# Eight-expert decoder on one core: combining, convolution and attention in one stage, K and V made beside the convolution

**Trace summary.** The page is one execution under the profiler, slowest core; times in us unless marked ns, Lnnn a source line. Parts: engine busy times, 40 slices in busy tenths (PEclk is TensorE's granted clock), DMA queues, the critical chain, the costliest instruction groups (busy, mean ns, idle before and its releaser), DMA issues. The chain is left out here.

```text
span 724.9 us, 11209 instructions
## 1 busy us (share of the span) xinstructions
PE 547.5 (76%) x3380; PEld 404.8 (56%) x3380; DVE 393.1 (54%) x1223; ACT 280.7 (39%) x653; POOL 184.6 (25%) x180
## 2 busy tenths in 40 slices
PE   3698899555409994068737999999985699999980
PEld 1376585554308884056624666676863366666650
DVE  6357878794614332853253436655636455555545
ACT  2818473823215662000013154435342155545540
POOL 1211405343444554011131000030421412332230
PEclk9659958856559998579977699989896699999995
DMA  9900002100022322373011000100030211111106
GB/s 288 253 1 1 1 0 74 38 12 18 26 74 71 84 79 68 93 299 161 0 31 39 5 30 1 31 30 1 31 96 15 73 34 45 46 40 43 45 26 174
DMA packets 45039, 44.88 MB, mean 62 GB/s; under 512 B 8141, under 2 KB 40031, under 8 KB 44255
## 3 DMA queue, kind: packets, MB, share of 16 engines
q1 hardware_dynamic: 34903, 31.14, 14.4%
q0 software_dynamic: 4544, 9.35, 4.0%
q10 hardware_dynamic: 5536, 3.68, 1.8%
HBM read 31.77 MB, written 12.38 MB: 61 GB/s over the span
## 5 line engine op out<-in xcount | busy, mean ns | idle before, releaser
L2513 POOL DMA_INDIRECT slot_rows<-xat_xn_all,xat_slot_i x32 | 31.0, 970 | 156.0 <-DVE xat_slot_i L2344 147.4
L2519 POOL DMA_INDIRECT outputs<-xat_xn,xat_kT x39 | 37.7, 967 | 96.4 <-DVE xat_xn L2481 96.4
L2160 ACT ACTIVATE xat_prob<-psum 128x512 f32<-128x512 f32 x64 | 32.8, 602 | 58.7 <-PE psum L1923 58.7
L1393 POOL DMA_INDIRECT outputs<-first_o,first_power x39 | 37.3, 957 | 39.3 <-DVE first_o L1317 39.3
L2274 DVE TENSOR_REDUCE conv_idft<-psum 128x4 f32<-128x1024 f32 x32 | 37.5, 1211 | 15.7 <-PE psum L1892 15.4
L2470 DVE TENSOR_SCALAR xat_prob<-psum 128x512 f32<-128x512 f32 x39 | 26.9, 691 | 28.7 <-PE psum L2092 28.6
L2236 ACT ACTIVATE xat_prob<-xat_prob 128x512 f32<-128x512 f32 x39 | 24.6, 630 | 45.2 <-DVE xat_prob L2470 45.2
L2106 PE MATMUL psum<-ffn_down,xat_prob 128*128 x312 | 41.4, 276 | 0.6 <-DVE xat_xn L2481 0.6
L2475 DVE TENSOR_TENSOR xat_prob<-xat_prob,psum 128x512 f32<-128x512 f32 x39 | 26.8, 686 | 27.1 <-ACT xat_prob L2236 27.1
L2092 PE MATMUL psum<-ffn_up,xat_rowT 128*128 x78 | 40.9, 607 | 0.0
L2093 PE MATMUL psum<-ffn_up,xat_rowT 128*128 x78 | 40.3, 598 | 0.0
(11 more groups left out here) (397 smaller groups left out, 1368.1 us busy)
## 6 DMA issues: line engine op xcount, KB each, us to landing
ffn_up<-in_ffn_up SPq DMA_DIRECT2D x1, 4096.0 KB, 13.9
first_power<-slot_rows SPq DMA_DIRECT2D x39, 64.5 KB, 1.8
xat_kT<-slot_rows SPq DMA_DIRECT2D x39, 64.5 KB, 1.8
dep_ctx<-in_ctx SPq DMA_DIRECT2D x1, 2048.0 KB, 9.8
ffn_down<-in_ffn_down SPq DMA_DIRECT2D x1, 2048.0 KB, 17.0
conv_dft<-in_ctxT SPq DMA_DIRECT2D x4, 512.0 KB, 3.9
ffn_up<-in_ffn_up SPq DMA_DIRECT2D x1, 1408.0 KB
x<-in_x SPq DMA_DIRECT2D x4, 256.0 KB, 4.4
```

The source lines that it names most:

```text
L1393: pool.indirect_dma_start(out=outputs_d, out_offset=bass.IndirectOffsetOnAxis(ap=row[:, n % ROW_LANES, D:D + 1].bitcast(U32), axis=0), in_ ...
L2160: act.activation(prob[:, s, hd, :, :], bank[RING[n % 4]].rearrange("p (a t) -> p a t", a=2), ACT.Exp, scale=XD ** -0.5).then_inc(probs_rea ...
L2513: pool.indirect_dma_start(out=rows_d, out_offset=bass.IndirectOffsetOnAxis(ap=slot_i[:, k, t:t + 1], axis=0), in_=xn_all[:, k, t, :], in_o ...
L2519: pool.indirect_dma_start(out=outputs_d, out_offset=bass.IndirectOffsetOnAxis(ap=row[:, n % ROW_LANES, D:D + 1].bitcast(U32), axis=0), in_ ...
```

**Old kernel.**

- median of 3 runs: 734.47 us (727.80 to 738.99)
- the profiled execution: 727.01 us, span 724.9 us
- granted TensorE clock, mean of the span: 0.83
- TensorE busy: 547.5 us, 76% of the span
- VectorE / ScalarE / GpSimd busy: 54% / 39% / 25%
- chain of waits: share of TensorE / VectorE / DMA: 35% / 7% / 2%

**Task.**

```python
# ... layer 0: retention, depooling, router and top-2 of 8 experts; its last step is
# x += w0 * expert_out0 + w1 * expert_out1          (combining)

xn = layernorm(x)
u  = xn @ Win.T + bin                                # layer 1: long convolution over the 256 tokens
y  = irfft(rfft(u, 512) * rfft(kernel, 512))[:256] + Dp * u
x  = x + y @ Wout.T + bout

xn   = layernorm(x)                                  # layer 1: attention on the context, 8 heads of 16
K, V = split(ctx @ W_src.T + b_src)                  # K and V do not depend on x
Q    = xn @ W_tgt.T + b_tgt
att  = softmax(mask(Q K^T / 4)) V
x    = x + concat(xn, att) @ W_out.T + b_out

# ... layer 1: shared expert, router and top-2 of 8 experts
```

**Change tried.** The three stages become two: `conv_layer` and the combining move into the block of attention and second experts (`conv_to_experts_layer`). K and V of all four pairs are made on TensorE between the steps of the convolution, through banks 6 and 7, and kept in four-deep buffers; the attention's loop makes no K or V. ScalarE, not VectorE, normalises for the convolution, and GpSimd adds `bout`; the combining, the statistics and the moments go pair by pair on VectorE. SyncE's clearing goes: TensorE and VectorE clear the first stage's semaphores at its end, half each. The loads for K and V, the context of each pair, the key mask and the rest of the expert outputs are issued at the new stage's start, the second experts' weights behind them.

Core of the diff (buffers, semaphores, renamed indices and removed helpers left out):

```diff
+            for stage in core.stage[0::2]:
+                pe.sem_clear(stage)
...
-            for t in range(NT):
-                if t % PAIR == 0:
-                    vec.wait_ge(got_loaded[t // PAIR], 16 * K)
-                for k in range(K):
-                    if k:
-                        vec.wait_ge(combined, K * t + k)
-                    vec.scalar_tensor_tensor(out=x[:, t, :], in0=got[:, t, k, :], scalar=weight[:, t, k:k + 1],
-                                             in1=x[:, t, :], op0=ALU.mult, op1=ALU.add).then_inc(combined, 1)
-                if t % PAIR == PAIR - 1:
-                    vec.wait_ge(combined, K * (t + 1))
-                    tile_stats(core, vec, t // PAIR)
+            for stage in core.stage[1::2]:
+                vec.sem_clear(stage)
...
-            core.clear_last_layer(sp)
+            def load_ctx(i):
+                sp.dma_start(ctxT[i], core.arg["ctxT"].rearrange("(a p) t -> p a t", p=P)[:, :, part(i, WIDE)]
+                             ).then_inc(ctx_loaded[i], 16)
+            core.load(sp, "kv")
+            load_ctx(0)
             sp.dma_start(mask_row[:, :], core.arg["xat_pick"]).then_inc(mask_loaded, 16)
+            core.load(sp, "qmask")
+            for i in range(1, PAIRS):
+                core.load_outputs(sp, 0, i)
+                load_ctx(i)
+            core.load(sp, "xat")
             sp.dma_start(gather[:, :, :], core.arg["gather"].rearrange("p (c n) -> p c n", c=8)).then_inc(consts_loaded, 16)
             sp.dma_start(spread[:, :, :], core.arg["spread"].rearrange("p (c n) -> p c n", c=8)).then_inc(consts_loaded, 16)
-            for i in range(PAIRS):
-                if i:
-                    sp.wait_ge(v_ready, i)
-                sp.dma_start(ctxT[:, :, :], core.arg["ctxT"].rearrange("(a p) t -> p a t", p=P)[:, :, i * WIDE:(i + 1) * WIDE]
-                             ).then_inc(ctx_loaded, 16)
+            core.load(sp, "ffn1")
...
             def make_k(i, g):
                 if g == 0:
-                    pe.wait_ge(ctx_loaded, 16 * i + 16)
+                    pe.wait_ge(ctx_loaded[i], 16)
+                    pe.wait_ge(masks_set, 2)
+                    wait_tiles(pe, v_copied, i)
+                else:
+                    wait_tiles(pe, k_copied, 2 * i)
                 for a in range(2):
-                    pe.matmul(bank[1 + g], wk[:, a, part(g)], ctxT[:, a, :], start=(a == 0), stop=False)
-                pe.matmul(bank[1 + g], pick_b[:, :], kmask_b[:, part(i, WIDE)], start=False, stop=True).then_inc(k_ready, 1)
+                    pe.matmul(bank[6 + g], wk[:, a, part(g)], ctxT[i][:, a, :], start=(a == 0), stop=False)
+                pe.matmul(bank[6 + g], pick_b[:, :], kmask_b[:, part(i, WIDE)], start=False, stop=True).then_inc(k_ready, 1)
...
-            fold_bias()
-            turn_x(0)
-            pe.wait_ge(masks_set, 2)
             make_k(0, 0)
             make_k(0, 1)
-            make_q(0, 0)
-            make_q(0, 1)
             make_v(0)
+            make_k(1, 0)
+            make_k(1, 1)
+            turn_conv(0)
+            make_u(0)
+            make_v(1)
+            transform(0)
+            for i in range(PAIRS):
+                if i + 1 < PAIRS:
+                    turn_conv(i + 1)
+                    make_u(i + 1)
+                if i == 0:
+                    make_k(2, 0)
+                    make_k(2, 1)
+                elif i == 1:
+                    make_v(2)
+                    make_k(3, 0)
+                elif i == 2:
+                    make_k(3, 1)
+                    make_v(3)
+                else:
+                    turn_x(0)
+                transform_back(i)
+                if i + 1 < PAIRS:
+                    transform(i + 1)
+                else:
+                    make_q(0, 0)
+                    make_q(0, 1)
+                    fold_bias()
+                finish_conv(i)
             for i in range(PAIRS):
...
-                    make_k(i + 1, 0)
...
-                    make_k(i + 1, 1)
...
-                if i + 1 < PAIRS:
-                    make_v(i + 1)
...
+            copy_k(0, 0)
+            copy_k(0, 1)
+            normalise_conv(0)
+            copy_v(0)
+            copy_k(1, 0)
+            copy_k(1, 1)
+            copy_cxT(0)
+            normalise_conv(1)
+            copy_v(1)
+            copy_cxT(1)
+            copy_k(2, 0)
+            copy_k(2, 1)
+            copy_yT(0)
+            normalise_conv(2)
+            copy_cxT(2)
+            copy_v(2)
+            copy_k(3, 0)
+            copy_yT(1)
+            normalise_conv(3)
+            copy_cxT(3)
+            copy_k(3, 1)
+            copy_v(3)
+            copy_yT(2)
             normalise(0)
             copy_xT(0)
-            copy_k(0, 0)
-            copy_k(0, 1)
-            copy_v(0)
+            copy_yT(3)
+            core.wait_loaded(act, "ffn1")
...
+            def combine(i):
+                tiles = range(PAIR * i, PAIR * (i + 1))
+                vec.wait_ge(core.got_loaded[i], 16 * K)
+                for k in range(K):
+                    for t in tiles:
+                        steps.done(vec.scalar_tensor_tensor(out=x[:, t, :], in0=core.got[:, t, k, :],
+                                                            scalar=core.first_weight[:, t, k:k + 1], in1=x[:, t, :],
+                                                            op0=ALU.mult, op1=ALU.add))
+                    steps.wait()
+                for t in tiles:
+                    steps.done(vec.bn_stats(core.raw[:, t, :], x[:, t, :]))
+                steps.wait()
+            def conv_moments(i):
+                pair_moments(core, vec, steps, part(i, PAIR), cst, cless, False, cmoments_ready)
...
+            combine(0)
+            conv_moments(0)
+            combine(1)
+            copy_u(0)
+            conv_moments(1)
+            products(0)
+            combine(2)
+            copy_u(1)
+            conv_moments(2)
+            products(1)
+            add_conv(0)
+            combine(3)
+            copy_u(2)
+            conv_moments(3)
+            products(2)
+            add_conv(1)
+            copy_u(3)
+            add_conv(2)
+            pair_moments(core, vec, steps, slice(0, PAIR * last), st, less, False, moments_ready)
+            products(3)
             core.wait_loaded(vec, "xat")
...
+            pool.memset(v[:, 0, :, :, :], 1.0).then_inc(v_set, 1)
+            pool.wait_ge(mask_loaded, 16)
+            pool.tensor_copy(pick_b[:, :], mask_row[:, :]).then_inc(masks_set, 1)
+            core.wait_loaded(pool, "qmask")
+            pool.tensor_scalar(kmask_b, qmask[0:1, :], 0.0, MASKED, ALU.is_equal, ALU.mult).then_inc(masks_set, 1)
+            for i in range(1, PAIRS):
+                pool.memset(v[:, i, :, :, :], 1.0).then_inc(v_set, 1)
+            for i in range(PAIRS):
+                pool.wait_ge(cxn_ready, 4 * i + 4)
+                at = part(i, PAIR)
+                pool.tensor_tensor(x[:, at, :], x[:, at, :], core.conv["bout"][:, :].unsqueeze(1).to_broadcast([P, PAIR, D]),
+                                   ALU.add).then_inc(x_biased, 1)
+                wait_tiles(pool, yT_ready, i)
+                for half, op in ((0, ALU.subtract), (1, ALU.add)):
+                    pool.wait_ge(products_ready, 4 * i + 2 * half + 2)
+                    pool.tensor_tensor(spec[:, 2 * half:2 * half + 2, :, :].rearrange("p m s d -> p (m s) d"),
+                                       prod[:, 2 * half, :, :], prod[:, 2 * half + 1, :, :], op).then_inc(spec_ready, 1)
+                if i == 0:
+                    core.wait_loaded(pool, "xat")
+                    pool.wait_ge(masks_set, 2)
+                    pool.tensor_scalar(qmask[:, :], qmask[:, :], w["rows"][:, 1:2], w["rows"][:, 2:3], ALU.mult,
+                                       ALU.add).then_inc(masks_set, 1)
```

More of the change, by code:

```diff
@@ L74, in close @@
         self.core.vector_base += self.n
[L77 to L103, removed]
 def unrolled_tiles(n_tiles, step):
@@ L130, in wait_tiles @@
         engine.wait_ge(sem, count)
[L133 to L141, removed]
 def rsqrt(vec, steps, out, v, tmp):
@@ L155, in rsqrt @@
         steps.done(vec.scalar_tensor_tensor(out=out, in0=tmp, scalar=1.5, in1=out, op0=ALU.add, op1=ALU.mult))
[L158 to L204, removed]
 class Core:
@@ L221, in __init__ @@
         self.raw = self.sb(ctx, "raw_stats", [P, NT, 6])
-        self.stats_ready, self.stats_counted = self.sem("stats_ready"), 0
+        self.got_loaded = [self.sem(f"got_loaded{q}") for q in range(PAIRS)]
+        self.first_weight = self.sb(ctx, "first_weight", [P, NT, K])
+        self.arena = self.sb(ctx, "arena", [P, 16 * WIDE])
+        self.got = self.arena[:, 0:8 * WIDE].rearrange("p (t k d) -> p t k d", t=NT, k=K)
         self.x = self.sb(self.ctx, "x", [P, NT, D])
@@ L332, in sem, with stage_sem, load_outputs @@
         return self.ctx.enter_context(self.nc.semaphore(name))
[L334 to L348, removed]
```

(139 more changed lines are left out.)

267 lines of the change are left out of this document (58 added, 209 removed).

**Outcome.** New time over old: 0.9688, so faster.

The changed kernel takes 710.66 us (median of 4 runs, 705.13 to 717.44) against 733.45 us before (median of 4, 727.80 to 738.99). The ratio is 0.9688, 95% interval 0.9633 to 0.9744; it leaves out the longest run of each kernel (738.99 and 717.44 us), which fell in a slower state that some executions show. The profiled execution took 713.85 us, its span is 711.9 us, 13.0 us less than the span shown of before.

A forecast was written before the change was run, and what follows sets the result against it. TensorE was taken as the bound: 73.4 us of work, about 10 of late start and 9 of bubbles make 92.4 against 110.9, gaining 18.5; plus 6, less about 2, leaves 23 or so. Forecast 711 us, between 699 and 723.

The forecast's parts named there:

- The attention bound by TensorE: Attention: TensorE busy 39.98 of 40 us; taking the products for K and V out removes 26.2 us from this dense stretch.
- The combining hidden behind the convolution: Convolution's start: three quarters of the combining hidden; TensorE starts about 10 us after 291.3, loads of 3 MB taking 13 us.
- TensorE's work as the bound: Convolution with K and V: TensorE sets the time, 47.2 + 26.2 = 73.4 us.
- Bubbles: Convolution: some 9 us of TensorE gaps, mostly in the last pair, which has no K or V left to fill them.
- The border: From convolution to attention, at 376 us: serial moments and mask work at the attention's start drop, about 6 us by estimate.
- the last pair's moments: End of the convolution: the moments of the last pair give back about 2 us of the gain.
- The strongest way to the other side: Loads crawl until 314 us, convolution begins later, attention gives back nothing: about 752 us; slower by over 2% had chance 0.04.

**Why the prediction was right, and where its sum was not.**

The prediction said 711 us and the kernel takes 710.66. The direction and the mechanism hold: TensorE idled around the convolution, and the merge with K and V moved there fills part of that idle time. The sum behind the number is another matter: its terms miss by several us each, and the misses cancel.

**What made it faster.** TensorE idles less. From the first combining to the first maxima of the last pair (VectorE's first reduction of that pair's scores) it idled 47.9 us before and 36.1 with the change, in the means of three and two traces, while its work changed little, 160.0 and 156.2 us. That makes the 15.5 us by which this part became shorter. Most of it shows in the attention: from the first maxima of the first pair to those of the last it takes 88.2 and 89.7 us in two traces, against 102.5 to 102.6 in three of before, 13.6 us less in the means. With the matmuls of K and V put back there alone, unused, it takes 102.8 us again and the kernel 724.63 us in place of 708.46. The granted clock is the same in these stretches, 0.88 to 0.90, so it is not that.

K and V are not free in their new place, though. With those of the last three pairs left out of the merged kernel, the stretch from the first combining to the first maxima takes 92.5 us (one trace) in place of 103.4: 10.9 of the 13.6 us are paid there, and the move by itself wins some 2.7. The other 12.8 us are what the merge of the stages wins: 92.5 us in place of the 105.3 of before, with the same products in the stretch. This split is a difference between runs; a merged kernel that makes K and V of these pairs in the attention alone was not run.

**The attention bound by TensorE: right, the size too large.** The prediction counted all of the 26.2 us of K and V as regained. Three quarters of that, about 19.7, lie in this stretch (the first pair's stand ahead of it), and 13.6 came back. TensorE's busy time fell by 15.6 us, from 99.6 to 84.0, and its idle time rose from 3.0 to 5.7: some of what is taken out of a full engine turns into waits. The busy time fell by less than 19.7 in part because 28 more of the products with V fall into the stretch (188 in place of 160, 1.7 us); the rest of the difference is open.

**The combining hidden behind the convolution: right, but the start was mis-sized.** The prediction let TensorE start about 10 us after the combining, by the bytes of the first loads over a measured rate (13 us, taken as 10 without a reason given); it starts 17 us after it. The load did land then, 301.2 us against a combining at 291.4. The sum left out that GpSimd converts the mask's row after it, for 7.10 us, where VectorE had taken 1.86 us for the same row before. So K begins 17.1 us after the combining, and the first turn, which stands behind K of two pairs and V of one in TensorE's order, comes at 322.25 us in place of 310.53. With the mask's row loaded by itself K begins 7.3 us sooner, the scores 7.4, and the kernel takes 700.85 us in place of 708.46. The conversion put back on VectorE was not tried.

**TensorE's work as the bound: half right.** 47.2 + 26.2 = 73.4 us was the forecast for the convolution with K and V, each product at its full time. From the first K to the first maxima 72.3 us are measured, but the first pair's turn, Q and first scores and the bias stand in that too, 4.8 us by their rows; the granted clock was 0.92 there, against 0.82 in the convolution of before (302 to 376 us). And the products are not worth their full time: leaving six K and three V out, 19.9 us by their rows with the mask's part, saved 10.9. Without them the pairs follow each other at 13.8 and 12.7 us in place of 15.2 and 14.2, with TensorE waiting for ScalarE, VectorE and GpSimd in turn; a second bound lies close behind TensorE.

**Bubbles.** 9 us were forecast, 13.5 are there (72.3 us of work in 85.8), 8.5 of them in the last pair, 19.9 us with 11.35 of TensorE work, as foreseen: it has no K or V left to fill it.

**The border.** The moments and masks ahead of the attention are hidden, as said, and far more with them. Before, 20.8 us lay between the border at 376 us and the first maxima, moments, normalising, K, Q and V of the first pair among them:

```profile
396.80 4.82 DVE L2274 TENSOR_REDUCE conv_idft<-psum 128x4 f32<-128x1024 f32 x4 [1.58 <-PE psum L1892]
```

By the prediction's terms 10.3 us of these were to stay: less a quarter of the 26.2 us for the first pair's K and V, less the 6 for moments and masks, and 2 more for the last pair's moments. Now the convolution's last addition ends at 393.4 us and the first maxima begin at 394.31, with four statistics between them:

```profile
392.68 0.69 DVE L2282 TENSOR_TENSOR x<-x,psum 128x512 f32<-128x512 f32 x1 [0.39 <-PE psum L1636]
...
394.31 4.82 DVE L2125 TENSOR_REDUCE conv_idft<-psum 128x4 f32<-128x1024 f32 x4
```

So the sum has the first maxima at 291.3 + 92.4 + 10.3 = 394.0 us, and they come at 394.31, but not by its terms: TensorE starts 7 us later than it said, and from there to the first maxima 85.8 us pass in place of 92.7.

**Why the total still fits.** Up to the last pair's maxima 22.5 us were forecast (18.5 around the convolution and 6 for moments and masks, less 2 for the last pair's moments), 19.7 of them in the attention and 2.8 ahead of it. 15.5 came, 13.6 and 1.9: nearly all that is missing is the attention's. Another 3.0 us in the means of the traces lie in the last pair and the routing behind it, where TensorE's granted clock differs between executions: 79.2 us at 0.80 and 83.9 at 0.73 before, 81.6 at 0.75 and 77.0 at 0.85 with the change, and the kernel that has K and V back in the attention takes 76.7. Whether the change favours the higher clock there or chance did is open. In all 19 us are traced (mean spans 727.4 and 708.5 us), while the medians lie 22.6 to 22.8 apart; the rest fell in executions that were not traced. That the time lies near the forecast follows from the mechanism; that it lies within half a microsecond of it is luck.

**The strongest way to the other side** was that slow loads hold K, and the convolution behind it, until 314 us. Its first half came true in kind: K was held until 308.5 us. Its second half, an attention that gives nothing back, did not; the 752 us that it was said to cost were given without a sum.

**The clearing pause.** SyncE's clearing put the first load 5.7 us behind the border before (305.4 to 311.1 us); nothing waited for it then, as its loads were the attention's, behind the convolution. Now the first load leaves with the border, at 291.38 us, and the start does hang on the loads, so with the clearing left in, the merge would probably have begun later still. That was not tried by itself.

**What to carry to other kernels.**

When work is moved into the gaps of an earlier stage, ask what it needs there and where it stands in the engine's order. Here, ahead of the stage's own first step it was paid in full, with every load and conversion it waits for; behind it a little over half rode in gaps. Work taken out of a stretch that an engine fills without a gap comes back in large part, 13.6 of 19.7 us here, but what it costs in its new place (10.9 us) has to be set against that. Sum a start by its whole chain, load, conversion and order, not by bytes over a rate. And where a total fits, hold it against the measurement term by term: two errors of 7 us cancelled here.

**What the runs showed of the hardware.**

GpSimd took 7.10 to 7.11 us for the key mask's conversion, one partition of 2048 fp32 values compared, scaled and written as bf16, in all five traces of kernels that convert it there; in the kernel of before VectorE took 1.86 us for it, and in the changed kernel GpSimd itself takes 2.19 us to scale 128 partitions of 2048 values in fp32.

```profile
375.91 1.86 DVE L2402 TENSOR_SCALAR xat_kmask_b<-xat_qmask 1x2048 bf16<-1x2048 f32 x1 [0.44 <-PEq L1456]
```

Which part is slow, the comparison or the bf16 output, no run here tells apart. The Trainium skill, "GPSIMD Engine Reference", section "4.1 Engine selection", holds an elementwise operation with one input to run at about line rate on GpSimd; the fp32 scaling is nearer to that, the conversion is 3.8 times VectorE's time, and the measurement decides.

VectorE's combining of a pair, eight operations with both tensors in SBUF, took 2.31 us beside GpSimd's memsets or nothing, 0.35 us each. Begun at 302.08 us, while GpSimd was converting the mask, it took 5.83, but the eight were not slowed alike: the first took 3.87 us, until 305.95, which is 4.7 us after the conversion began, and the other seven 0.34 to 0.35 us each, though the conversion ran until 308.38. In three more traces of this order the first operation took 3.92 to 3.96 us and also ended 4.7 us after the conversion's start. It cost nothing here, as TensorE was waiting for the mask itself. The later pairs' combinings, beside GpSimd's additions and its scaling of the mask, took 5.88 us at 332.43 and 3.24 at 348.35. In the kernel that loads the mask's row by itself the conversion, from 294.15 to 301.25 us, met the small operations of the moments, which take 0.16 to 0.17 us elsewhere:

```profile
294.85 3.84 DVE L280 TENSOR_TENSOR xat_rln_mean<-raw_stats 128x4 f32<-128x4 f32 x1
...
298.87 2.41 DVE L283 TENSOR_SCALAR xat_rln_mean<-xat_rln_mean 128x4 f32<-128x4 f32 x1
298.95 2.35 DVE L284 TENSOR_SCALAR xat_rln_v<-xat_rln_v 128x4 f32<-128x4 f32 x1
```

The first ended 4.5 us after the conversion began, the other two with its end. The Trainium skill, "SBUF — State Buffer", section "SBUF: two separate sides", says that a VectorE operation with two inputs in SBUF and a GpSimd operation that reads SBUF lock each other out, the second waiting until the first has ended. The trace agrees that an operation of VectorE is held and not merely slowed, but not that such ones are held until GpSimd's ends: in the changed kernel seven ran to their end in the last 2.4 us of the conversion.
